# Two attention layers, an expert FFN and a ternary FFN on one core: integer codes in a float's low half, a turned operand of maxima, and the inner variance on ScalarE

## The diff under test

Three things are changed, and the slots of `AT` are set anew for all steps.

1. The quantization rounds by adding a constant. The constant now also carries 0x4300, so that the low 16 bits of the fp32 sum hold the integer's code. TensorE turns these low halves directly (a view of every second bf16), and ScalarE's copy out of PSUM reads them as int16 and takes 0x4300 away. VectorE's second pass, which subtracted the constant and wrote bf16, is gone for the rows of x3 and of h.
2. The turned maxima are no longer made by VectorE (a transpose of 32x32 blocks and a product with a block mask, 128 rows x 128). TensorE turns the 128x32 operand in one transpose, and ScalarE copies its 32 rows into a 128-row operand that is zero elsewhere. Two steps, `m_turn` and `m_copy`, join the table. The four loads of the FFN's vectors start after the first batch's combination, and VectorE and GpSimd wait for them later.
3. The inner norm's sum comes with the GELU, by its accumulator. VectorE makes the negative mean; ScalarE squares the centred rows in a pass of its own whose accumulator is the sum of squares. Batch 1 keeps its inner rows in another buffer.

The core of the diff:

```diff
-            pool.wait_ge(sem("ffn_loaded"), 16 * 4)
             gather(1)
             for b in range(2, BATCH):
                 gather(b)
                 combine(b)
+            pool.wait_ge(sem("ffn_loaded"), 16 * 4)
...
+            def turn_shift(b, qt):
+
+                u = (0, 4)[qt]
+                pe.wait_ge(sem("shift_split"), b * TPB + qt + 1)
+                if b * U + u >= 2:
+                    pe.wait_ge(sem("exp_done"), b * U + u - 1)
+                pe.transpose(bf(bank[2][0:2 * HEADS, 0:P // 2]), ms[:, qt, :], ident_b[:]) \
+                    .then_inc(sem("shift_turned"), 1)
...
+            def codes(ap):
+                return ap.bitcast(BF16).rearrange("p (n w) -> p n w", w=2)[:, :, 0]
...
                     ins = pe.transpose(bf(bank[7][:, :])[:, k * P:(k + 1) * P],
-                                       h2q[:, j * INNER + k * P:j * INNER + (k + 1) * P], ident_b[:])
+                                       codes(hbs[c][:, j, k * P:(k + 1) * P]), ident_b[:])
...
+            def copy_shift(b, qt):
+                act.wait_ge(sem("shift_turned"), b * TPB + qt + 1)
+                if b == 0:
+                    act.wait_ge(sem("values_made"), VALUES_MADE)
+                if b >= 1:
+                    act.wait_ge(sem("sT_ready"), U * (b - 1) + LAST_OF[qt])
+                act.copy(shift_b[0:2 * HEADS, qt, :], bf(bank[2][0:2 * HEADS, 0:P // 2])).then_inc(sem("shift_ready"), 1)
...
-                    act.copy(h2qT[:, j * INNER:(j + 1) * INNER], bf(bank[7][:, :])) \
+                    act.activation(h2qT[:, j * INNER:(j + 1) * INNER], bank[7][:, :].bitcast(I16), ACT.Copy,
+                                   bias=-float(STEP_CODE)) \
                         .then_inc(sem("h2qT_copied"), 1)
...
-                        act.activation(hb[:, j, :], hb[:, j, :], ACT.Gelu).then_inc(sem("gelu_done"), 1)
+                        act.activation(hb[:, j, :], hb[:, j, :], ACT.Gelu, accum_out=hsum[:, j:j + 1]) \
+                            .then_inc(sem("gelu_done"), 1)
                     act.preload_act_table_set(EXP_LN)
                 for i in due(b, t, "h_root"):
                     g = groups_of(b)[i]
                     lo, hi = FFN[g][1:]
                     act.wait_ge(sem("h_var"), g + 1)
-                    root(hv[:, 1, lo:hi], hmv[:, lo:hi, 1], 1.0, eps[:, 0:1]).then_inc(sem("h_rooted"), 1)
+                    for j in range(lo, hi):
+                        act.activation(sqj, hb[:, j, :], ACT.Square, bias=hmv[:, j, 0:1], accum_out=hmv[:, j, 1:2]) \
+                            .then_inc(sem("act_chain"), 1)
+                        rooted[0] += 1
+                        act.wait_ge(sem("act_chain"), rooted[0])
+                    root(hv[:, 1, lo:hi], hmv[:, lo:hi, 1], 1.0 / INNER, eps[:, 0:1]).then_inc(sem("h_rooted"), 1)
...
                 then(dve.tensor_copy(ms[:, qt, 0:HEADS], m))
-                then(dve.tensor_tensor(ms[:, qt, HEADS:2 * HEADS], m, ms[:, qt, 0:HEADS], ALU.subtract))
-                then(dve.transpose(msT[:, qt, :], ms[:, qt, :]))
...
-                dve.tensor_tensor(shift_b[:, qt, :].rearrange("p (g q) -> p g q", g=4),
-                                  msT[:, qt, :].unsqueeze(1).to_broadcast([P, 4, 32]),
-                                  own_block.unsqueeze(2).to_broadcast([P, 4, 32]), ALU.mult) \
-                    .then_inc(sem("shift_ready"), 1)
+                dve.tensor_tensor(ms[:, qt, HEADS:2 * HEADS], m, ms[:, qt, 0:HEADS], ALU.subtract) \
+                    .then_inc(sem("shift_split"), 1)
...
             def inner_stats(g):
                 c, lo, hi = FFN[g]
-                hb = hbs[c]
                 for j in range(lo, hi):
                     dve.wait_ge(sem("gelu_done"), c * TPB + j + 1)
-                    for n in range(2):
-                        ins = dve.bn_stats(st2[:, 2 * j + n, :], hb[:, j, n * 512:(n + 1) * 512])
-                then(ins)
-                for j in range(lo, hi):
-                    ins = dve.bn_aggr(hmv[:, j, :], st2[:, 2 * j:2 * j + 2, :])
-                ins.then_inc(sem("h_var"), 1)
-                dve.wait_ge(sem("h_var"), g + 1)
-                later(dve.tensor_scalar(hv[:, 0, lo:hi], hmv[:, lo:hi, 1], LN_EPS, None, ALU.add))
+                dve.tensor_scalar(hmv[:, lo:hi, 0], hsum[:, lo:hi], -1.0 / INNER, None, ALU.mult) \
+                    .then_inc(sem("h_var"), 1)
...
                 for j in range(lo, hi):
-                    dve.tensor_scalar(hb[:, j, :], hb[:, j, :], hsc[:, 3, j:j + 1], INT_ROUND, ALU.mult, ALU.add) \
-                        .then_inc(sem("h_steps"), 1)
-                if c >= 1 and lo == 0:
-                    dve.wait_ge(sem("h2qT_ready"), TPB * c)
-                for j in range(lo, hi):
-                    dve.wait_ge(sem("h_steps"), c * TPB + j + 1)
-                    dve.tensor_scalar(h2q[:, j * INNER:(j + 1) * INNER], hb[:, j, :], INT_ROUND, 127.0,
-                                      ALU.subtract, ALU.min).then_inc(sem("h2q_ready"), 1)
+                    dve.tensor_scalar(hb[:, j, :], hb[:, j, :], hsc[:, 3, j:j + 1], STEP_ROUND, ALU.mult, ALU.add) \
+                        .then_inc(sem("h2q_ready"), 1)
```

More of the change, by code:

```diff
@@ L16 @@
 I32 = mybir.dt.int32
+I16 = mybir.dt.int16
 U32 = mybir.dt.uint32
@@ L50 @@
 VCOLS = 32
-VALUES_MADE = 2 + BATCH + P // HEADS + 3 + 2 * BATCH
+VALUES_MADE = 2 + BATCH + P // HEADS + 1 + 2 * BATCH
 LATE_LOADS = 4
@@ L64 @@
 INT_ROUND = 1.5 * 2.0 ** 23
+STEP_CODE = 0x4300
+STEP_ROUND = INT_ROUND + STEP_CODE
 NEG = -2.0 ** 40
@@ L77 @@
     {
[L78 to L89, removed]
@@ L107 @@
[L107 to L112, removed]
-    },
-    {
[L115 to L149, removed]
-    },
@@ L188 @@
-    {
[L189 to L206, removed]
-        "h_norm": [],
[L208 to L223, removed]
@@ new lines @@
+        "scores": [9, 11, 13, 15, 17, 18, 20, 21, 25, 36, 40, 52],
+        "turned": [29, 35, 48, 58, 75, 78, 81, 84, 92, 93, 98, 100],
+        "weigh": [49, 56, 65, 69, 83, 89, 94, 96, 97, 103, 109, 111],
+        "o_turn": [73, 112],
+        "q_turn": [None, 6],
+        "x3_turn": [122],
+        "up": [123, 129],
+        "h_turn": [189, 194],
+        "down": [194, 204],
+        "exps": [30, 33, 38, 41, 50, 53, 61, 63, 72, 77, 85, 87],
+        "o_copy": [44, 95],
+        "q_root": [1],
@@ new lines @@
+        "q_part": [2, 3, 5],
+        "q_copy": [None, 14],
+        "x3_root": [105],
+        "x3_copy": [114],
+        "acts": [138],
+        "h_root": [157],
+        "h_norm": [167],
+        "h_sq": [177],
+        "h_copy": [196, 197],
+        "largest": [22, 28, 31, 34, 37, 45, 47, 55, 57, 60, 64, 68],
+        "shift": [39, 69],
+        "o_add": [83, 112],
+        "q_combine": [0],
+        "q_norm": [4],
+        "q_rest": [8, 10],
+        "x3_stats": [116],
+        "x3_quant": [117],
@@ new lines @@
+        "inner": [124, 125],
+        "h_stats": [148],
+        "h_rstd": [182],
+        "h_largest": [195],
+        "h_quant": [202],
+        "finish": [229],
+        "m_turn": [19, 67],
+        "m_copy": [23, 42],
+    },
+    {
+        "scores": [54, 59, 70, 80, 91, 111, 113, 121, 131, 131, 135, 136],
+        "turned": [118, 118, 118, 119, 146, 147, 151, 152, 158, 160, 162, 162],
+        "weigh": [124, 132, 133, 137, 153, 154, 159, 162, 174, 183, 184, 185],
+        "o_turn": [150, 188],
+        "q_turn": [43, 71],
+        "x3_turn": [219],
+        "up": [224, 225],
+        "h_turn": [278, 287],
+        "down": [283, 290],
+        "exps": [99, 110, 111, 123, 150, 150, 157, 161, 166, 167, 168, 173],
+        "o_copy": [145, 181],
+        "q_root": [7],
+        "q_part": [16, 24, 26],
+        "q_copy": [32, 46],
+        "x3_root": [201],
+        "x3_copy": [215],
+        "acts": [222],
+        "h_root": [223],
+        "h_norm": [238],
+        "h_sq": [249],
+        "h_copy": [274, 301],
+        "largest": [74, 79, 90, 101, 106, 108, 120, 124, 126, 126, 126, 127],
+        "shift": [102, 134],
+        "o_add": [171, 205],
+        "q_combine": [12],
+        "q_norm": [27],
+        "q_rest": [43, 49],
+        "x3_stats": [221],
+        "x3_quant": [230],
+        "inner": [231, 235],
+        "h_stats": [254],
+        "h_rstd": [265],
+        "h_largest": [275],
+        "h_quant": [279],
+        "finish": [286],
+        "m_turn": [107, 144],
+        "m_copy": [88, 140],
+    },
@@ new lines @@
+    {
+        "scores": [139, 141, 142, 144, 148, 149, 152, 155, 156, 163, 165, 173],
+        "turned": [178, 179, 187, 190, 207, 207, 220, 236, 241, 248, 250, 253],
+        "weigh": [192, 196, 212, 213, 228, 234, 239, 253, 255, 260, 261, 268],
+        "o_turn": [227, 274],
+        "q_turn": [115, 141],
+        "x3_turn": [293],
+        "up": [297, 300],
+        "h_turn": [359, 362],
+        "down": [364, 372],
+        "exps": [180, 181, 194, 203, 211, 216, 218, 226, 232, 237, 243, 244],
+        "o_copy": [217, 263],
+        "q_root": [45],
```

(121 more changed lines are left out.)

17 lines of the change are left out of this document (removed).

## What the kernel has to compute

```python
x = x + L0_xattn(layernorm(x), ctx)            # fp8 product with the context
x = x + L0_ffn(layernorm(x))                   # 64 experts, 4 for each token
x = x + L1_xattn(layernorm(x), ctx, ctx)       # 16 heads of 16, causal, softmax over 256 keys
x = x + L1_ffn(layernorm(x))

def L1_ffn(x):
    h = silu(bitlinear158(x, w1, b1))          # 256 -> 1024
    h = gelu(h, approximate=False)
    h = layer_norm(h, ln_g, ln_b)              # mean and variance over 1024
    return bitlinear158(h, w2, b2)             # 1024 -> 256

def bitlinear158(x, w, b):
    x = x * rsqrt(mean(x * x) + 1e-5)
    scale = 127 / clip(max(abs(x)), 1e-5)
    xq = clip(round(x * scale), -128, 127) / scale
    wq = ternary(w)                            # -1, 0 or 1 times a mean
    return xq @ wq.T + b
```

## Baseline

| quantity | value |
|---|---|
| time, median of 3 runs | 438.01 us (436.7 to 440.0) |
| the profiled execution | 439.07 us, span 437.0 us |
| VectorE (DVE) busy | 308.1 us, 71% |
| TensorE (PE) busy | 254.5 us, 58% |
| ScalarE (ACT) busy | 193.1 us, 44% |
| GpSimd (POOL) busy | 158.3 us, 36% |

### Its profile

How to read it: one execution, slowest core, us unless ns; L and a number is a source line. 1 busy time by engine, 2 the same in 40 slices (tenths; PEclk the granted TensorE clock), 3 DMA queues, 4 the chain that set the end, 5 groups by cost and what they waited for, 6 DMA issues and landing times. The chain is left out here.

```text
span 437.0 us, 7684 instructions
## 1 busy us (share of the span) xinstructions
PE 254.5 (58%) x2548; PEld 202.9 (46%) x2548; DVE 308.1 (71%) x810; ACT 193.1 (44%) x404; POOL 158.3 (36%) x179
## 2 busy tenths in 40 slices
PE   0124234400988999979606559566767787475404
PEld 0013123300877899968405448445545665253202
DVE  3678899730233455598448974999997899899883
ACT  1223311130433445633512337358766873774662
POOL 2222176775000903497274597900400040040000
PEclk9999999999989999998955688789999898977655
DMA  8999999222999468433552212000000000000000
GB/s 251 386 336 272 309 317 302 98 103 102 286 298 273 143 199 266 131 111 108 165 168 74 61 38 74 24 2 1 2 0 26 1 1 2 25 1 1 24 1 24
DMA packets 43878, 54.70 MB, mean 125 GB/s; under 512 B 3776, under 2 KB 40896, under 8 KB 43840
## 3 DMA queue, kind: packets, MB, share of 16 engines
q1 hardware_dynamic: 40768, 45.82, 35.4%
q0 software_dynamic: 3072, 8.39, 6.0%
HBM read 36.37 MB, written 17.83 MB: 124 GB/s over the span
## 5 line engine op out<-in xcount | busy, mean ns | idle before, releaser
L847 PE MATMUL bank<-xeT,arena 128*96 128x96 f32 x512 | 57.6, 258 | 0.1
L1536 DVE TENSOR_TENSOR hTe<-sg,bank 96x96 f32<-96x96 f32 x64 | 15.9, 249 | 55.3 <-PE bank L857 37.8
L847 PEld LDWEIGHTS bank<-xeT,arena 128*96 128x96 f32 x512 | 52.3, 175 | 0.5 <-ACT xeT L1167 0.4
L674 POOL DMA_INDIRECT arena<-expert_rows,slot x32 | 32.5, 1017 | 27.0 <-issue 17.5
L857 PE MATMUL bank<-arena,hTe 96*96 96x256 f32 x128 | 39.9, 395 | 3.5 <-DVE ye L1545 3.5
L1002 PE MATMUL bank<-arena 96*128 96x128 bf16 x192 | 35.6, 238 | 8.9 <-DVE arena L1735 5.2
L1167 ACT COPY xeT<-bank 128x192 f32<-128x192 f32 x64 | 20.4, 318 | 46.1 <-PE bank L837 45.9
L597 POOL DMA_INDIRECT slot_rows<-x1n,slot x32 | 31.6, 986 | 19.4 <-issue 16.2
L985 PE MATMUL bank<-arena 96*128 96x128 bf16 (+1 forms) x128 | 27.4, 284 | 18.3 <-DVE snm L1721 13.2
L837 PE MATMUL bank<-ident_f,xe 96*128 96x96 f32 x128 | 22.5, 261 | 25.3 <-DMA xe<-slot_rows 25.3
L1004 PE MATMUL bank<-arena 128*128 128x128 bf16 x192 | 35.6, 237 | 0.0
(11 more groups left out here) (246 smaller groups left out, 706.5 us busy)
## 6 DMA issues: line engine op xcount, KB each, us to landing
arena<-in_L_ffn_gate_up_proj SPq DMA_DIRECT2D x6, 1536.0 KB, 17.6
slot_rows<-zero SPq DMA_DIRECT2D x4, 1536.0 KB, 13.5
xe<-slot_rows SPq DMA_DIRECT2D x64, 96.0 KB, 2.9
expert_rows<-ye SPq DMA_DIRECT2D x64, 96.0 KB, 2.2
arena<-in_L_ffn_down_proj SPq DMA_DIRECT2D x6, 768.0 KB, 17.4
arena<-in_L_ffn_gate_up_proj SPq DMA_DIRECT2D x4, 768.0 KB, 5.8
arena<-in_ctx SPq DMA_DIRECT2D x2, 1024.0 KB, 7.9
arena<-in_L_ffn_w SPq DMA_DIRECT2D x4, 512.0 KB, 5.3
```

The source lines that it names most:

```text
L674: pool.indirect_dma_start(out=yg[:, n * D:(n + 1) * D], out_offset=None, in_=ys[0:MAIN, :], in_offset=at[k], bounds_check=MAIN - 1, oob_is ...
L847: ins = pe.matmul(bank[2 + u % 2][0:INTER, half * SLOTS:(half + 1) * SLOTS], arena[:, bass.ds(e * EW + (2 * k + half) * INTER, INTER)], xe ...
```

## Forecast, written ahead of the run

The prediction took VectorE to set the pace behind about 285 us. From 438 us it took 10 for that stretch, added 1 at the end and took 1 for the loads: about 428 us, range 418 to 437.

## Measured

The edit saved 4.0% of the run time.

The changed kernel took 420.71 us (median of 4 runs, 419.32 to 421.59) against 437.64 us (436.7 to 440.0) for the kernel before: a ratio of 0.9602, 95% interval 0.9554 to 0.9651, or 16.9 us less. The profiled execution took 421.23 us, its span is 419.5 us.

What follows compares the result with a forecast made beforehand.

Steps and rivals of the forecast that it cites:

- its largest term: Stretch behind about 285 us, bounded by VectorE: 10 us shorter, a little over half of 17 us.
- 23 us that leave VectorE: Statistics, second passes, spreading of maxima, aggregation and block transposes leave VectorE: about 23 us; new small operations return about 1.5 us.
- 17 of them: About 17 us of VectorE's savings lie in the stretch it bounds; some 4 us lie in the last 35 us.
- The statistics: Inner norm behind 262 us: its statistics leave VectorE, 10.0 us.
- The maxima: Behind 262 us: spreading the transposed maxima over four blocks leaves VectorE, 3.9 us; block transposes come on top.
- the second pass, 7.1 us of the sum: Quantization: VectorE's pass subtracting the rounding constant and writing bf16 goes, 5.2 us for h, 1.9 us for x3.
- ScalarE about as full as VectorE: In the VectorE-bound stretch: ScalarE gains about 13 us and stands near 75 of some 85 us, alternating with VectorE.
- this rival: Squares queue on ScalarE ahead of awaited exponentials: 2 us longer per batch, nothing won, 445 us; slower by over 1%: 0.09.
- The end, forecast 1 us longer: Last two tiles: squares follow the table load, each root about 1 us later; last quantization saves 0.7 us; net plus 1.
- The loads, forecast to win 1 us at most: First gathers: later loads of the FFN vectors free their transfers, 1 us at most.

## Review

### Why the forecast held, and why not for its reasons

**The main cause.** Of the five things in the change (codes in the low half, turned maxima, later loads, variance on ScalarE, new slots) two carry most of the gain, some 10 of 16.9 us: the new slots of the queues, and the codes, with which the second pass of the quantization is gone. The kernel before with these two and nothing else took 426.87 us against 437.58 us, a ratio of 0.9755 (0.9681 to 0.9828), and from the last expert's copy to the end it needs 211.9 us where the kernel before needs 225.8 and the whole change 212.5. Each works without the other: the new slots alone gave 6.2 us (432.37 us against 438.61), the codes in the old slots 4.6 us (433.01 against 437.58), and the second pass put back into the changed kernel cost 7.6 us (428.32 against 420.71). The intervals of the first two (0.9798 to 0.992, 0.9844 to 0.9937) leave out no change.

The forecast was 428 us, the measured time 420.71 us; that it came so near is in good part luck, since its largest term was right in size for another reason. Of the 17.5 us by which the profiled execution is shorter, 4.3 us ahead of the end of the experts and 2.5 us in the tail had no term in it.

**The body, forecast 10 us shorter, measured 10.7.** The body is the stretch from the end of batch 1's combination of expert rows to the last attention sum, 157.8 us before. Its size was forecast right by luck; the step that led to it was not right. It took 23 us that leave VectorE as one sum, put 17 of them in the stretch that VectorE bounds, and let a little over half of those show; the new slots, which alone make the body 5.7 us shorter (152.1 us), it did not count. And the 23 us are not alike. The statistics were the largest item, 10.0 us; with the variance back on VectorE the kernel took 417.75 us, no more than the 420.71 us of the changed kernel, and its body is 1.1 us shorter. The maxima were put at 3.9 us and more; with them back on VectorE the body is 145.7 us against 147.1, and the time 422.09 us, 1.4 us more and within the scatter. Only the second pass, 7.1 us of the sum, came through for the most part: without it the body is 6.1 us shorter in the old slots (151.7 against 157.8), 4.5 us in the new ones (147.6 against 152.1).

What the traces show of the difference is a chain. The second pass stands between the quantization and TensorE's transposes. The timeline of all engines at one batch, VectorE's passes and TensorE's transposes behind them, before:

```profile
319.89 1.42 DVE L1850 TENSOR_SCALAR arena<-arena,hsc 128x1024 f32<-128x1024 f32 x2
321.22 1.29 DVE L1856 TENSOR_SCALAR arena<-arena 128x1024 bf16<-128x1024 f32 x2
...
321.96 0.62 PE L1070 MATMUL bank<-ident_b,arena 128*128 128x128 bf16 x8 [0.91 <-DVE arena L1856]
```

and after:

```profile
311.95 1.42 DVE L1875 TENSOR_SCALAR arena<-arena,hsc 128x1024 f32<-128x1024 f32 x2
...
312.76 0.62 PE L1087 MATMUL bank<-ident_b,arena 128*128 128x128 bf16 x8 [0.76 <-DVE arena L1875]
```

The first transpose starts 0.8 us behind the start of the quantization where it was 2.1 us, and VectorE is free 1.3 us sooner. Nothing was put elsewhere for it: eight transposes take 0.62 us from either layout, and ScalarE's copy with the constant takes 1016 ns on average where the plain one took 1006. The statistics, too, stood in a chain; but they were replaced by a longer one on ScalarE (2.7 us from the last GELU to the logarithm of the root, 1.6 before).

**ScalarE about as full as VectorE.** The forecast expected this, and it was right: from 280.6 to 370 us ScalarE is busy 72.42 of 89.40 us, VectorE 69.28. It is the likely reason why the variance won nothing: in the body VectorE now waits 4.5 us for the roots behind the squares, and TensorE 8.9 us for exponentials, where with the variance back on VectorE the one wait is gone and the other is 7.0 us. The forecast named this rival for the whole change, 2 us for each batch and nothing won, 445 us. The profiles point to a milder form of it: with the variance on ScalarE the part behind the experts takes 212.5 us, with it on VectorE 210.0. By the times it is 3 us (420.71 against 417.75), which is not shown: the intervals (0.9554 to 0.9651, 0.9453 to 0.9592) overlap.

**The end, forecast 1 us longer.** The forecast had the squares behind the last table load, and the roots of the last tiles later by about 1 us each. The mechanism was right and of the right size: the squares stand behind the table load, and from the last GELU to the logarithm it takes 2.7 us where it took 1.6; from the last SiLU to the end of the span 21.4 us where it was 20.6. But the tail as a whole, from the last attention sum on, became 2.5 us shorter. That goes with the new slots: alone they bring it from 36.3 to 33.5 us, and of the eight kernels the two in the old slots have tails of 36.3 and 35.8 us, the six in the new ones 32.1 to 34.0. The forecast looked only at the two ends of the old chain.

**The loads, forecast to win 1 us at most.** The FFN's loads were moved behind the first combination of expert rows. The first combination starts 2.6 us sooner behind the experts, and 2.5 us are lost again at batch 1, whose gathers now share the transfers. The net is nil.

**Left out of the forecast: the slots.** The sum had no term for the order of the queues. With the new slots alone VectorE's busy time in the body falls from 136.5 to 126.1 us by the same program; the product with the block mask falls from 810 to 384 ns on average, a subtraction of 128x512 from 1346 to 686. So part of the busy time that the forecast read as work was waiting. The timelines before, of GpSimd and then of VectorE, show one such product beside a GpSimd operation, and a later one without:

```profile
282.23 1.27 POOL L704 TENSOR_TENSOR x<-x,arena 128x512 f32<-128x512 f32 x1
```

```profile
282.61 1.04 DVE L1735 TENSOR_TENSOR arena<-arena 128x128 bf16<-128x128 bf16 x1
...
299.62 0.29 DVE L1735 TENSOR_TENSOR arena<-arena 128x128 bf16<-128x128 bf16 x1
```

Of the six products in the 3.9 us that the forecast read, this one and one of 1.73 us ran beside GpSimd, the other four took 0.29 us each; more than half of the 3.9 us was waiting. The Trainium skill, in "SBUF — State Buffer", section "Who interferes with whom", says that VectorE instructions with two SBUF inputs contend with GpSimd's reads from SBUF, through a port that the two share. The trace agrees for this product and this subtraction, which read two operands in SBUF: the subtraction took 2.63 and 2.71 us beside GpSimd's products and sums, 0.68 or 0.69 us the other four times. Seven groups together are shorter by 15.3 us with the new slots, and all of their long instances before run beside GpSimd; two of the seven (a cast and a scaling, 3.1 us) read one operand, and this rule does not reach them. That the whole 10.4 us are such waits is inferred from these rows; no run took GpSimd away, and whether the body is shorter by these waits or by the order of the queues itself was not separated.

**Left out, too: GpSimd's set-up.** The new zero operand is made by a memset of 0.30 us where the block mask's took 0.09. Behind it, VectorE's pass over the ternary weights starts 0.24 us ahead of the long memsets, where the two started within 0.02 us: it takes 1.72 us and they 5.25, where it took 4.17 us and they 3.60. From there to the last expert's copy 17.7 us pass where it was 20.8. With the former steps put back, together with the maxima on VectorE, it was 4.17 and 3.61 us again, and 19.3 us. So 1.6 us of the gain go with set-up steps that nobody meant to time; the other 1.5 us of this stretch are not explained by them, and the memset was not changed alone. The same section of the Trainium skill, "SBUF — State Buffer", puts it so: "Issue order, not op shape, decides who blocks." The three profiles with the new steps agree, in that the pass, first by 0.24 us, is the short one and the memsets the long ones; in the five with the former steps the starts lie too close to tell who came first.

**What stays open.** Between the 426.87 us of slots and codes and the 420.71 us of the whole change lie 6 us, and the part behind the experts is equal. About 3 us lie between the ternary pass and the last expert's copy (20.9 against 17.7 us), of which 1.6 go with GpSimd's set-up; another 3 us lie ahead of it in the profiles (the ternary pass starts at 192.4 us in the one, at 189.2 us in the other), where nothing was changed. This start lies between 188.7 and 190.9 us in the four kernels made from the changed one and between 190.4 and 195.8 us in the kernel before and the three made from it, one profile for each, and why was not tried. And the slots were given as a whole; which of their moves counts was not taken apart.

### What to carry to other kernels

Take work off a busy engine where another engine waits for the result at once: a pass of 0.69 us for each tile that stood before the transposes was worth more than 10 us of statistics that only changed the engine. Before a long duration on VectorE is counted as work, compare it with the shortest of its kind; if they differ by several times, look at what GpSimd does beside it, since then the order of the queues may be the cheaper remedy. And when transfers are moved out of one wait, look for the wait that they will meet next.

### What was not expected of the hardware

A view of every second bf16 of a row of fp32 is turned by TensorE as fast as a packed row: 0.62 us for eight blocks of 128x128 from either, with a granted clock of 1.00 in both stretches. ScalarE reads int16 out of PSUM, adds a constant and writes bf16 in 1016 ns for 128x1024, where the plain bf16 copy took 1006 ns. And with set-up steps in which one GpSimd memset takes 0.30 us in place of 0.09, VectorE's pass behind it takes 1.72 us in place of 4.17, and GpSimd's next memsets 5.25 us in place of 3.60, in all three profiles of the one kind and all five of the other.
